# Attention: the two pairs of maxima ahead of the slot's four scores

**Profile.** The page is one execution under the profiler, slowest core; times in us unless marked ns, Lnnn a source line. Parts: engine busy times, 40 slices in busy tenths (PEclk is TensorE's granted clock), DMA queues, the critical chain, the costliest instruction groups (busy, mean ns, idle before and its releaser), DMA issues. The chain is left out here.

```text
span 5654.6 us, 94379 instructions
## 1 busy us (share of the span) xinstructions
PE 4930.4 (87%) x31737; PEld 2087.4 (37%) x31737; DVE 4211.4 (74%) x4747; ACT 3453.7 (61%) x6146; POOL 1491.6 (26%) x951
## 2 busy tenths in 40 slices
PE   5777777777766999997899999999999999999995
PEld 3234224234233656564233333333333333333334
DVE  5996986996983111111988888888888888888886
ACT  5765655765652111111577777777777777777772
POOL 1864864864862000001762000100001000010004
PEclk8998998998998999998899999999999999999997
DMA  3303003003004121122433112111122111211116
GB/s 102 110 15 120 0 15 120 1 15 105 1 21 129 56 74 58 61 65 62 114 107 88 33 39 52 48 33 37 37 48 49 32 40 35 48 49 37 37 32 181
DMA packets 365418, 326.19 MB, mean 58 GB/s; under 512 B 172644, under 2 KB 331432, under 8 KB 363112
## 3 DMA queue, kind: packets, MB, share of 16 engines
q1 hardware_dynamic: 344104, 261.15, 16.5%
q0 software_dynamic: 20896, 59.67, 3.7%
HBM read 193.08 MB, written 127.08 MB: 57 GB/s over the span
## 5 line engine op out<-in xcount | busy, mean ns | idle before, releaser
L1507 DVE TENSOR_REDUCE at_mpart<-at_ps 128x1 f32<-128x1024 f32 x2080 | 2445.5, 1219 | 360.6 <-PE at_ps L1385 350.6
L1490 ACT ACTIVATE at_E<-at_ps 128x512 f32<-128x512 f32 x4096 | 2126.8, 602 | 565.1 <-PE at_ps L1397 561.0
L1397 PE MATMUL at_ps<-at_qs,at_ks 98*128 98x512 bf16 x4096 | 1240.7, 385 | 16.7 <-ACT at_E L1490 15.9
L1405 PE MATMUL at_ps<-at_E,at_vst 128*32 128x256 f32 x16400 | 1098.1, 385 | 55.3 <-ACT at_mneg L1475 55.3
L1383 PE MATMUL at_ps<-at_ks,at_qs 64*128 64x512 bf16 x2080 | 657.3, 388 | 25.2 <-DVE at_mpart L1507 22.9
L1385 PE MATMUL at_ps<-at_kb,at_qb 64*128 64x512 bf16 x2080 | 657.3, 388 | 0.0
L854 POOL TENSOR_TENSOR l_work<-l_work 128x1024 f32<-128x1024 f32 x256 | 604.4, 2361 | 78.8 <-DVE l_work L863 70.0
L1405 PEld LDWEIGHTS at_ps<-at_E,at_vst 128*32 128x32 f32 x16400 | 439.6, 109 | 472.5 <-ACT at_E L1490 298.3
L1397 PEld LDWEIGHTS at_ps<-at_qs,at_ks 98*128 98x128 bf16 x4096 | 316.0, 97 | 793.2 <-ACT at_E L1490 616.1
L750 PE MATMUL l_ps<-l_bc,l_sel 96*128 96x512 bf16 x1024 | 313.4, 395 | 288.6 <-DVE l_work L863 126.7
L1098 PE MATMUL ff_ps<-ff_xt,ff_w 128*128 128x512 f32 x1280 | 558.6, 595 | 0.8 <-ACT ff_xt L1144 0.8
(11 more groups left out here) (206 smaller groups left out, 4475.0 us busy)
## 6 DMA issues: line engine op xcount, KB each, us to landing
at_ks<-kp SPq DMA_DIRECT2D x396, 64.0 KB
ff_xin<-xd SPq DMA_DIRECT2D x41, 512.0 KB, 4.4
xd<-l_zero SPq DMA_DIRECT2D x4, 5120.0 KB, 33.4
yd<-ff_yout SPq DMA_DIRECT2D x40, 512.0 KB, 3.2
at_qs<-qp SPq DMA_DIRECT2D x132, 128.0 KB
at_qb<-qp SPq DMA_DIRECT2D x132, 128.0 KB
ff_w<-in_eW SPq DMA_DIRECT2D x9, 1024.0 KB, 5.7
ot<-at_osb SPq DMA_DIRECT2D x516, 17.0 KB
```

The costliest lines, as they stand in the source:

```text
L1397: pe.matmul(S[chunk_bank(u, l)], m.ks[0:STACK + 2, j, bass.ts(kt, P)], m.qs[0:STACK + 2, j, half * QB + hf * BANK:half * QB + (hf + 1) * B ...
L1405: mm = pe.matmul(O[32 * q:32 * q + 32, :], m.vst[:, par, 2 * sl + kk, :], m.E[:, sl % 4, kk, bass.ts(q, QG)], start=(sl == 0 and kk == 0), ...
L1490: act.activation(m.E[:, sl % 4, c // 2, bass.ts(c % 2, BANK)], S[chunk_bank(u, l)], ACT.Exp, scale=SCALE).then_inc(s.ex, 1)
L1507: dve.tensor_reduce(m.mpart[:, job:job + 1], ring[n % 2].rearrange("p a b -> p (a b)"), AX_X, ALU.max).then_inc(s.ring_free, 1)
```

**Old kernel.**

| what | value |
| --- | --- |
| profiled execution | 5656.15 us |
| its span | 5654.6 us |
| PE busy | 4930.4 us (87%) |
| VectorE busy | 4211.4 us (74%) |
| ScalarE busy | 3453.7 us (61%) |
| score matmuls, L1397 | 4096, 1240.7 us |
| V products, L1405 | 16400, 1098.1 us |
| maxima, L1383 and L1385 | 2080 each, 657.3 us each |
| exponentials, L1490 | 4096, 2126.8 us |
| reductions, L1507 | 2080, 2445.5 us |

**Task.**

```python
q1, q2 = (q[:, :H2], q[:, H2:])
k1, k2 = (k[:, :H2], k[:, H2:])
v1, v2 = (v[:, :H2], v[:, H2:])
a1 = jax.nn.softmax(jnp.einsum('bhnd,bhmd->bhnm', q1, k1) * scale, axis=-1)
x1 = jnp.einsum('bhnm,bhmd->bhnd', a1, v1).transpose(0, 2, 1, 3).reshape(Bb, Nn, C // 2)
a2 = jax.nn.softmax(jnp.einsum('bhnd,bhmd->bhnm', q2, k2) * scale, axis=-1)
x2 = jnp.einsum('bhnm,bhmd->bhnd', a2, v2).transpose(0, 2, 1, 3).reshape(Bb, Nn, C // 2)
out = jnp.concatenate([x1 - lv * x2, x2], axis=-1) @ Wp.T + bp
```

**Change tried.** Within each slot the three first scores no longer stand ahead of the maxima. Both pairs of maxima come first, then the turn where there is one, then all four scores, then the V products. What is computed, the buffers and the waits of each instruction stay the same; the orders of the other engines are untouched.

```diff
                     for sl in range(SLOTS_A):
-                        for c in range(3):
-                            score(4 * sl + c, u, t, j, half)
                         for kh in range(2):
                             peak(8 * half + sl, kh, nxt, PRO + local, w())
                             local += 1
                         if sl == TURN_AT:
                             pe.wait_ge(s.o_copy, t + 1)
                             turn(t + 2)
-                        score(4 * sl + 3, u, t, j, half)
+                        for c in range(4):
+                            score(4 * sl + c, u, t, j, half)

                         pe.wait_ge(s.ex, CHUNKS * t + 4 * sl + EX0)
                         if sl == TURN_AT:
                             pe.wait_ge(s.mneg, t + 2)
                         values((sl - 1) % SLOTS_A, (j if half or sl else j + 1) % 2)
```

**Forecast.** TensorE was taken to set the pace, standing for a score bank after the change. 896 x 0.38 = 340 and 128 x 0.67 = 86 made 426 us, taken as 420: 6075 us, range 6010 to 6140.

**Outcome.** The kernel now needs 7.7% more time.

With the change the kernel takes 6089.79 us (median of 8 runs, 6079.84 to 6106.36), beside 5659.02 us for the kernel before (8 runs). The ratio is 1.0766, 95% interval 1.0752 to 1.0780: 431 us slower. The profiled execution took 6095.27 us, its span 6093.7 us.

What follows compares the result with a forecast made beforehand.

Steps and rivals of the forecast that it cites:

- TensorE sets the pace of a slot: In an ordinary slot of 2.62 us, TensorE goes on nearly without a stop, while ScalarE has 2.06 us of exponentials.
- the fourth score would start 0.51 + 0.60 + 0.03 = 1.14 us behind the first: Ordinary slot: exponential starts 0.51 us after first score, takes 0.60 us, handing over about 0.03 us; TensorE stands until then.
- an ordinary slot 3.00 us: Maxima 0.54 us, wait until fourth score 1.11 and about 0.03, then 1.32 to the V products' end: 0.38 us more.
- the slot with the turn 0.67 us more: V products wait for the negated maximum after the third exponential; that chain starts behind maxima and turn, an estimated 0.67 us later.
- Its sum: Over 1024 slots: 896 x 0.38 = 340 us and 128 x 0.67 = 86 us, together 426 us more.
- That discount: At the first slots, some already have longer waits, so 420 us was taken in place of 426 us.
- The strongest way to the other side: ScalarE keeps far enough ahead, TensorE doesn't stop; only 0.1 us saved in 1024 slots, 5555 us; chance of faster 0.03.

**Why the prediction was right.**

The main cause of the loss is a wait for a score bank. There are three, so the fourth score of a slot can't start before the slot's first exponential has emptied one, and with the maxima moved ahead TensorE has nothing to issue in that time. With a fourth score bank (and half of the maxima left out to make room for it) the period of an ordinary slot was 2.51 us; with half of the maxima left out and three banks it stayed 3.02 us, like the change's.

- The forecast was 6075 us, range 6010 to 6140, and 6089.79 us was measured: 420 us more than before were forecast, and 431 came. The direction and the size hold.
- It said that TensorE sets the pace of a slot. The traces bear it out: halving VectorE's reductions gained nothing (6096.61 us, one run), and each kernel that filled TensorE's gap gained: 5837.97 us with one pair of maxima back between third and fourth score, 5893.69 us with the V products there instead. (A slot's four exponentials are 2.07 us in the row, where it wrote 2.06; nothing hangs on it.)
- It said that the fourth score would start 0.51 + 0.60 + 0.03 = 1.14 us behind the first. It is 1.15 us: first score at 4020.65, first exponential at 4021.15, fourth score at 4021.80 us.
- It gave an ordinary slot 3.00 us, which is 0.38 us more than before. It is 3.01 to 3.02 us and 0.395 more, which is 0.50 us of standing less 0.10 us for the switch saved. The switch was priced by two kernels without the bank's wait (four score banks, half of the maxima left out): 2.51 us in the new order and 2.61 in the old. The Trainium skill, "TensorEngine Tiling (Array Packing)", section Key Properties, says that a change of the tiling mode drains TensorE; the 0.10 us by which a slot with one change fewer between scores, maxima and V products is shorter agrees with that.
- It gave the slot with the turn 0.67 us more, from the chain of three exponentials, negated maximum and V products that now starts behind maxima and transposition. It gave this as an estimate without its working; in the trace the maxima of that slot start at 4026.15 and its first score at 4026.82, 0.67 us. With the old order put back in that slot alone the kernel took 5999.96 us and the loss shrank by 79 us, or 0.62 us a step.
- Its sum was 426 us, and it then took 420, since some first slots of a step had longer waits already. That discount was mistaken: 431 us were measured, and the trace's step, 3.42 us longer than before, gives 438 for 128 steps.
- The strongest way to the other side was, it said, that TensorE doesn't stop for the bank and saves a switch in each of 1024 slots, with 5555 us. The saving is real, but the bank's wait of 0.50 us is five times as large. And even without that wait (four banks, half of the maxima) the new order took 5791.27 us, where the old order took 5653.09 us: the two intervals at the turn are longer (6.87 us, where they are 5.96), and the mean granted clock is lower (0.95 and 0.99 from 3400 to 5500 us).

**What to carry to other kernels.**

In an engine that issues in order, count what stands between a buffer's last use and its next: with a ring of three, the fourth job of a row needs the other engine's start delay and one whole job of it (here 0.51 + 0.60 us) to be covered by unrelated work, and that work belongs between the third and the fourth job, not ahead of the first. Sorting work by kind saves its switches (0.10 us each here), but a slot got shorter by it only with a ring as deep as the row is long: with four banks for four scores it took 2.51 us and not 2.61. Even then the kernel as a whole didn't gain (5791.27 us, where the old order took 5653.09), so look also at the rare slot: with the change, the one in eight with a serial chain through TensorE and ScalarE took some 79 of the 431 us.

**What the runs showed that was not expected.**

- TensorE's clock fell within a kernel that keeps it busy over nine tenths of the time. With the V products between third and fourth score, TensorE stood 0.32, 0.34 and 0.80 us within one slot of the turn, and in some steps the granted clock then went from 1.00 to 0.50 for about 3 us, so that three scores took 1.46 us and not 0.82, and 1.53 us were lost in the step that was measured. In other steps the same three stops left it at 1.00. With four banks and the new order TensorE stood 0.32 and 1.31 us and the mean clock from 3400 to 5500 us was 0.95. With the change itself, whose turn's slot mostly has 0.34 and 0.80 us, the mean is 1.00, but it has such falls too, three from 3400 to 5500 us; one came behind stops of 1.04, 0.63, 0.34 and 0.80 us. The two levels are those that the Trainium skill, "TensorE: Matmul & The Clock Gate", section Part 1, names, 1.2 and 2.4 GHz; the trace agrees with 0.50 and 1.00. Why the clock falls behind one such slot and not behind another stays open. The fall with the change itself:

```profile
3953.00:3956.00 3.00, 3.00 (x21) 0.70 (x13) 1.28 (x2) 0.41 (x2) 0.00 (x0) 0.50 0.18 47
```

- A late fourth score is not free where the next slot copies the output: the copy stands behind the slot's last exponential in ScalarE's row of work, and the transposition behind the copy. With the V products between third and fourth score, the two intervals at the turn took 7.08 us, 0.44 us more than was expected.
- The idle time in a row of TensorE understates what is lost: with the change it says 0.34 us beside the fourth score, where the starts show 0.50 us.
